# Attention of a fused embedding kernel: causal mask added by TensorE, row maximum read from PSUM, exponentials head by head, and routing of tokens spread over eleven steps

## The chip, the cores and the metric

One NeuronCore of a Trainium2 chip runs the whole kernel as one program. The metric is the device time in microseconds (us) of one execution; of several executions the median counts. PE is TensorE (matmuls), PEld its weight loads, DVE is VectorE, ACT is ScalarE, POOL is GpSimd, SP is SyncE, which issues DMAs.

## The reference, cut to what matters

A batch of 32 sequences, each of 93 tokens (16 image patches and 77 text tokens) with 192 features, is embedded and goes through a causal attention with 12 heads of 64, a second attention with 12 heads of 16 that has no mask, and a mixture of 8 experts of which each token takes the best two:

```python
scores = einsum('bqhe,bkhe->bhqk', q, k) / sqrt(64)
scores = where(causal, scores, -inf)
pattern = softmax(scores); z = einsum('bhqk,bkhe->bqhe', pattern, v)
h = h + z @ W_O + b_O                     # first attention
...
att = softmax(einsum('bhqd,bhkd->bhqk', q, k) * 16 ** -0.5)   # second
x = x + o @ proj_w + proj_b
...
logits = h2 @ gate_w + gate_b
wts, sel = top_k(logits, 2)               # routing
```

## The kernel before, in words

The program has three parts: text and image embedding (up to about 164 us of the trace), attention (164 to about 1085 us) and the experts. The change touches attention alone, except for the constants that POOL prepares and for the names of two banks.

A sequence is padded from 93 to 96 rows (SL = 96, S = 93). Its 12 heads are worked on in **units** of four heads (UH = 4), three units for the first attention (kind "a") and three for the second (kind "b"). Time is cut into **steps** t. `unit_at(t)` gives each step at most one unit; six steps (PER = 6) are one sequence: its three "a" units in the even places and the three "b" units of the sequence three before in the odd ones. Four sequences are a **group** (G = 4), so a **round** of 24 steps is one group; there are eight. All engines run the same loop `attn_steps` over t, each with its own body `step(t)`, and meet at semaphores. Within a step each engine does its pieces strictly in the order in which they are written.

For a unit, `scores(unit)` on PE (L1417, L1421) writes four heads' products into the two banks of `s_pair`. DVE adds the mask into an SBUF tile (L1155; `causal` for "a", `padded`, which only closes the three padding keys, for "b"), which frees `s_pair` by `score_out`, and takes the row maximum (L1158). POOL subtracts it (L728). One or more steps later ACT takes the exponential of all four heads at once (L878). Three steps after the scores (LAG_T = 3) PE transposes the four heads (L1434) into one of two `t_bank`s, ACT copies them out (L873), and four steps after (LAG_PV = 4) PE multiplies by v (L1448) into one of two `z_bank`s, from which DVE divides by the sum (L1181, L1184).

Between these, PE does **fills**, pieces of other work whose order is `fills_of(t)`: projections of the next group (`q`, `k`, `v`; six 384-column matmuls each, L1377), the output product `wo` (L1484), the transposes `zT`, `yT`, `z2T`, `h2T`, `qk2` and `v2` for the second attention, `pj` (L1508), and once a round `gate` (L1518) and `rank` (L1521, L1522). A fill takes the next of two banks (`g_bank`, `FILLS[label] % 2`) and waits until the fill two before it has been copied out. ACT copies out q, k, v and most others; DVE takes `wo`, `pj`, `gate`, `rank` and half of `nT`, computes the layer norms' statistics (L1025, L1132), and normalises (L1035, L1138); POOL computes the inverse roots (L709), adds rows, and scatters routed rows to memory (L772).

`AFTER` is a table that says how many steps after its sequence's start a piece is due; GATE = 52, RANK and SCATTER are numbers of steps in the same sense. In steps GATE to GATE + 3 of each round DVE runs `route(n, stage)`: 28 tiny operations on 96x32 or less, each waited for by the next (`link`), in four stages; a fifth follows one step after `rank`. In the first stages fall the statistics of the group after next (STATS0, steps 54 to 57).

## Time and profile before

| | us |
|---|---|
| median of 3 runs | 1427.52 (1423.44 to 1433.01) |
| the profiled execution's own time | 1430.81 |
| its span in the trace | 1429.0 |
| mean granted clock of TensorE | 0.807 |
| attention, first scores to the last rows of PE | 164 to about 1085 |

The span runs from the first to the last instruction; the execution's own time is 1.8 us more. A timeline gives start and length of instructions in us from the span's start, merged where they repeat. A window gives each engine's busy time in a stretch and the granted clock as a share of 2.4 GHz; the clock has two levels, 1.00 and 0.50 (1.2 GHz), and a value between is a mixture. The trace shows one fp32 matmul as two MATMUL instructions.

### The profile page before, as it was taken

How to read it: one execution, taken by the hardware profiler on the slowest of the kernel's cores; microseconds unless marked ns; L12 is line 12 of the kernel's file. 1: busy time of each engine (PE TensorE's matmuls, PEld its weight loads, DVE VectorE, ACT ScalarE, POOL GpSimd, SP SyncE). 2: the span in 40 equal slices, each digit the busy share in tenths (PEclk: the TensorE clock that was granted, in tenths of full speed). 3: DMA queues.
4: the chain of work that ended last, by engine and by line, in shares of the span. 5: the costliest groups of instructions: out<-in, count | busy, mean ns of one | idle time of the engine just before them, and what ended most of it. 6: DMA issues, size and time to landing. Idle time of an engine off the chain costs nothing.

```text
span 1429.0 us, 25987 instructions
## 1 busy us (share of the span) xinstructions
PE 1254.3 (88%) x8965; PEld 1122.9 (79%) x8965; DVE 723.7 (51%) x2017; ACT 519.8 (36%) x1211; POOL 463.6 (32%) x580
## 2 busy tenths in 40 slices
PE   2867999998999999999999999988982689999991
PEld 1656888887888888888888888877871689999991
DVE  4087256665356444546534643446453245555554
ACT  0333544553254334335434433423330223333330
POOL 5260133343343343235234324325344012112110
PEclk9888999997598569659758956756655699999996
DMA  8402000000000000000000000000003841111128
GB/s 173 85 20 58 1 9 2 10 8 11 6 13 10 9 13 14 9 9 15 4 7 12 10 1 13 14 0 14 14 9 77 192 126 39 42 40 41 42 60 244
DMA packets 62965, 52.58 MB, mean 37 GB/s; under 512 B 29071, under 2 KB 57220, under 8 KB 62869
## 3 DMA queue, kind: packets, MB, share of 16 engines
q1 hardware_dynamic: 42003, 35.90, 9.9%
q0 software_dynamic: 11024, 12.83, 3.4%
q10 hardware_dynamic: 9842, 2.57, 1.0%
q8 instruction: 60, 0.98, 0.3%
q14 instruction: 36, 0.29, 0.1%
HBM read 32.69 MB, written 18.48 MB: 36 GB/s over the span
## 4 chain that ended last, share of the span: by engine, by line
PE 75%; DVE 10%; DMA 5%; issue 3%; ACT 2%; POOL 2%; ACTq 1%; DVEq 0%; SPq 0%; POOLq 0%
PE bank L1377 14%; PE bank L1448 9%; PE s_pair L1551 9%; PE bank L1484 7%; PE bank L1563 7%; PE bank L1434 6%; PE bank L1495 5%; PE s_pair L1421 4%; PE s_pair L1417 4%; PE bank L1499 3%; DMA y_d<-y_row,xt 2%; POOL xs_d L772 1%; DVE txt_h L1015 1%; ACTq L795 1%; PE s_pair L1328 1%
## 5 line engine op out<-in xcount | busy, mean ns | idle before, releaser
L728 POOL TENSOR_TENSOR score<-score,smax 96x384 f32<-96x384 f32 x192 | 160.0, 833 | 422.4 <-DVE smax L1158 421.5
L1448 PE MATMUL bank<-v,eT 96*96 96x65 f32 (+1 forms) x1536 | 192.5, 270 | 1.0 <-ACT eT L873 0.8
L873 ACT COPY eT<-bank 96x384 f32<-96x384 f32 x192 | 91.3, 475 | 270.8 <-PE bank L1434 270.3
L1448 PEld LDWEIGHTS bank<-v,eT 96*96 96x96 f32 x1536 | 186.3, 203 | 3.5 <-issue 1.3
L1551 PE MATMUL s_pair<-xT,w_now 96*128 96x128 f32 (+1 forms) x1296 | 158.7, 280 | 3.2 <-DVE w_now L462 1.8
L1551 PEld LDWEIGHTS s_pair<-xT,w_now 96*128 96x128 f32 (+1 forms) x1296 | 156.5, 196 | 4.0 <-DVE xT L1267 4.0
L781 POOL DMA_INDIRECT y_d<-y_row,xt x54 | 51.9, 961 | 247.2 <-DVE y_row L1290 247.2
L1434 PE MATMUL bank<-ident,score 96*96 96x96 f32 x768 | 122.9, 293 | 3.0 <-ACT score L878 3.0
L1563 PE MATMUL bank<-w_now,hidT 128*128 128x192 f32 x648 | 115.9, 329 | 0.0
L1155 DVE TENSOR_TENSOR score<-s_pair,padded 96x384 f32<-96x384 f32 x96 | 52.9, 551 | 119.7 <-PE s_pair L1421 118.7
L709 POOL TENSOR_TENSOR ln_rstd<-ln_var,neg_half 96x1 f32<-96x1 f32 (+2 forms) x72 | 48.8, 678 | 193.4 <-DVE ln_var L1198 119.8
L1158 DVE TENSOR_REDUCE smax<-score 96x4 f32<-96x384 f32 x192 | 105.4, 549 | 6.6
L1155 DVE TENSOR_TENSOR score<-s_pair,causal 96x384 f32<-96x384 f32 x96 | 52.6, 548 | 110.9 <-PE s_pair L1417 110.4
L936 ACT ACTIVATE hidT<-s_pair 128x384 f32<-128x384 f32 x108 | 52.7, 491 | 150.8 <-PE s_pair L1551 150.8
L1563 PEld LDWEIGHTS bank<-w_now,hidT 128*128 128x128 f32 x648 | 105.3, 192 | 0.4
L1484 PE MATMUL bank<-wo,z1T 128*96 128x192 f32 x384 | 103.0, 440 | 0.5 <-ACT z1T L903 0.5
L878 ACT ACTIVATE score<-score 96x384 f32<-96x384 f32 x192 | 100.3, 522 | 5.2 <-POOL score L728 5.2
L1267 DVE TENSOR_SCALAR xT<-bank,g2col,b2col 96x128 f32<-96x128 f32 x108 | 39.2, 402 | 121.9 <-PE bank L1537 121.9
L1434 PEld LDWEIGHTS bank<-ident,score 96*96 96x96 f32 x768 | 79.2, 146 | 24.8 <-issue 9.5
L772 POOL DMA_INDIRECT xs_d<-rows,posi x64 | 85.3, 1333 | 24.4 <-issue 13.6
L1484 PEld LDWEIGHTS bank<-wo,z1T 128*96 128x96 f32 x384 | 84.2, 228 | 7.3 <-ACT kT L895 0.6
L1417 PEld LDWEIGHTS s_pair<-kT,qT 64*96 64x96 f32 x768 | 49.5, 194 | 36.5 <-issue 20.7
(240 smaller groups left out, 2340.1 us busy)
## 6 DMA issues: line engine op xcount, KB each, us to landing
experts_w<-in_L_ffn_w SPq DMA_DIRECT2D x16, 576.0 KB
xt<-xs_d SPq DMA_DIRECT2D x54, 97.0 KB, 1.9
r_d<-r_out SPq DMA_DIRECT2D x8, 279.0 KB
txt_d<-txt_h SPq DMA_DIRECT2D x22, 84.0 KB, 1.7
h_in<-txt_d SPq DMA_DIRECT2D x8, 231.0 KB
last_r<-r_d SPq DMA_DIRECT2D x3, 576.0 KB, 6.6
last_ya<-y_d SPq DMA_DIRECT2D x3, 576.0 KB, 8.7
last_yb<-y_d SPq DMA_DIRECT2D x3, 576.0 KB, 7.3
```

What stands on the lines that cost most here:

```text
L728: pool.tensor_tensor(score[:, k % 4], score[:, k % 4], smax[:, k % 4].unsqueeze(2).broadcast_to([SL, UH, SL]), ALU.subtract).then_inc(s["s ...
L772: pool.indirect_dma_start(out=xs_d, out_offset=bass.IndirectOffsetOnAxis(ap=posi[0:S, n % 2, choice, g:g + 1], axis=0), in_=rows[0:S, n % ...
L878: act.activation(score[:, k % 4], score[:, k % 4], ACT.Exp).then_inc(s["exp_done"], 1)
L1155: dve.tensor_tensor(score[:, k % 4].rearrange("p (r j) t -> p r (j t)", r=2), s_pair[0:SL, :, 0:2 * SL], (causal if unit[0] == "a" else pa ...
L1158: dve.tensor_reduce(smax[:, k % 4], score[:, k % 4], AX.X, ALU.max).then_inc(s["smax_done"], 1)
L1377: ins = pe.matmul(to, a.bitcast(F32R), b.bitcast(F32R), start=first and k == 0, stop=last and k == len(products) - 1)
L1417: ins = pe.matmul(to, qT[half, n % 2, 2 * u + j, own], kT[half, n % 2, 2 * u + j, own], start=True, stop=True)
L1434: ins = pe.transpose(t_bank[k % 2][0:SL, h * SL:(h + 1) * SL], score[:, k % 4, h, :], ident[0:SL, 0:SL])
L1448: ins = pe.matmul(z_bank[k % 2][0:SL, h * w:(h + 1) * w], eT[:, k % 2, at * SL:(at + 1) * SL], v, start=True, stop=True)
L1484: ins = pe.matmul(bank[0:SL, 0:D], z1T[:, c, :], wo[:, c, :], start=c == 0, stop=c == PAIRS - 1)
L1551: ins = pe.matmul(banks[2 + h][:, j * 128:(j + 1) * 128], w1_now[0:HALF + c, p % 2, c, first:first + 128], xT[0:HALF + c, p % 2, c, :], st ...
L1563: ins = pe.matmul(banks[6 + par][:, 0:D], hidT[:, par, c * 128:(c + 1) * 128], w2_now[:, par, c * D:(c + 1) * D], start=c == 0, stop=c == ...
```

## The change

- **Mask.** `causal` and the identity are rounded copies for TensorE (`causal_r`, `ident_r`, float32r). For an "a" unit PE first multiplies identity by mask into each bank of `s_pair` (two matmuls of 192 columns) and then adds the scores on top. Keys are cut to 93, so `padded` is gone.
- **Maximum.** DVE takes the negated maximum straight from `s_pair`, one instruction. The addition (L1155) and POOL's subtraction (L728) are gone.
- **Exponentials.** ACT takes them head by head, four instructions of 93 columns from `s_pair` with the negated maximum as bias. `s_pair` is free for the next scores only after these (`exp_done`).
- **Order.** PE's scores stand at the end of a step, where they stood at its start. Maximum and exponentials of a unit are one step behind its scores (LAG_MAX = 1), transposes two, products with v three.
- **Banks.** Fills go round four banks (RING = 4). Two come from `t_bank` and `z_bank`, which have one bank each now.
- **Who does what.** k and v are copied out by DVE and no longer by ACT; normalising into `n0` and `n1` is done by POOL and no longer by DVE.
- **Routing** is cut into stages 0 to 10, one each step; `rank` is due at GATE + 8 and the scatter at GATE + 11.

```diff
-LAG_T, LAG_PV = 3, 4
+LAG_MAX, LAG_T, LAG_PV = 1, 2, 3
+RING = 4
...
-AFTER = {"zT": 10, "wo": 11, "yT": 14, "qk2": 15, "v2": 16, "z2T": 28, "pj": 30, "h2T": 33}
+AFTER = {"zT": 9, "wo": 11, "yT": 14, "qk2": 15, "v2": 16, "z2T": 28, "pj": 30, "h2T": 33}
-EX, RANK, SCATTER = GATE + 2, GATE + 7, GATE + 9
+EX, RANK, SCATTER = GATE + 4, GATE + 8, GATE + 11
...
-        t_bank, z_bank = banks[4:6], banks[6:8]
-        g_bank = banks[0:2]
+        t_bank, z_bank = banks[4], banks[5]
+        g_bank = banks[0:2] + banks[6:8]
...
@@ POOL, step @@
-                    pool.wait_ge(s["smax_done"], k + 1)
-                    pool.tensor_tensor(score[:, k % 4], score[:, k % 4], smax[:, k % 4].unsqueeze(2).broadcast_to([SL, UH, SL]),
-                                       ALU.subtract).then_inc(s["shifted"], 1)
...
+                    pool.wait_ge(s["ln1_rstd"], q + 1)
+                    pool.tensor_scalar(n1[:, q % 2], h_res[:, q % (2 * G)], ln1["mv"][:, q % 2, 0:1], ln1["rstd"][:, q % 2, 0:1], ALU.subtract, ALU.mult).then_inc(s["ln1_n"], 1)
...
@@ ACT, step @@
-                unit = unit_at(t - LAG_T + 1)
+                unit = unit_at(t - LAG_MAX)
                 if unit:
                     k = ORDER[unit]
-                    act.wait_ge(s["shifted"], k + 1)
-                    act.activation(score[:, k % 4], score[:, k % 4], ACT.Exp).then_inc(s["exp_done"], 1)
+                    act.wait_ge(s["max_ready"], k + 1)
+                    at_least(act, s["et_done"], k - 1)
+                    for at in range(UH):
+                        ins = act.activation(score[:, k % 2, at, 0:S], s_pair[0:SL, at // 2, at % 2 * SL:at % 2 * SL + S], ACT.Exp, bias=nmax[:, k % 2, at:at + 1])
+                    ins.then_inc(s["exp_done"], 1)
...
@@ DVE, step @@
-                unit = unit_at(t)
+                unit = unit_at(t - LAG_MAX)
                 if unit:
                     k = ORDER[unit]
                     dve.wait_ge(s["score_done"], k + 1)
-                    at_least(dve, s["et_done"], k - 3)
-                    dve.tensor_tensor(score[:, k % 4].rearrange("p (r j) t -> p r (j t)", r=2), s_pair[0:SL, :, 0:2 * SL],
-                                      (causal if unit[0] == "a" else padded)[:].rearrange("p (r j) t -> p r (j t)", r=2), ALU.add).then_inc(s["score_out"], 1)
-                    dve.wait_ge(s["score_out"], k + 1)
-                    dve.tensor_reduce(smax[:, k % 4], score[:, k % 4], AX.X, ALU.max).then_inc(s["smax_done"], 1)
+                    at_least(dve, s["exp_done"], k - 1)
+                    dve.tensor_reduce(nmax[:, k % 2].rearrange("p (r j) -> p r j", r=2), s_pair[0:SL, :, 0:2 * SL].rearrange("p r (j t) -> p r j t", j=2)[:, :, :, 0:S],
+                                      AX.X, ALU.max, negate=True).then_inc(s["max_ready"], 1)
...
-                if n is not None and place < 4:
+                if n is not None and place < 11:
                     route(n, place)
...
@@ PE, scores and step @@
-                at_least(pe, s["score_out"], k)
+                at_least(pe, s["exp_done"], k)
+                if kind == "a":
+                    for r in range(2):
+                        pe.matmul(s_pair[0:SL, r, 0:2 * SL], ident_r[:].bitcast(F32R), causal_r[:].bitcast(F32R).rearrange("p a b -> p (a b)"), start=True, stop=False)
...
-                    at_least(pe, s["et_out"], k - 1)
+                    at_least(pe, s["et_out"], k)
...
-                    at_least(pe, s["z_out"], k - 1)
+                    at_least(pe, s["z_out"], k)
...
+                unit = unit_at(t)
+                if unit:
+                    scores(unit)
```

Three places show how the instructions move. The first is PE from the `gate` fill of the first routing (step 52) on. Before:

```order
L1518 MATMUL bank0<-wgate,h2T 96x8 x8
L1421 MATMUL s_pair<-k2T,q2T 96x96 x4
L1434 MATMUL bank5<-ident,score 96x96 x4
L1448 MATMUL bank6<-v2,eT 96x17 x4
L1484 MATMUL bank1<-wo,z1T 96x192 x6
L1417 MATMUL s_pair<-kT,qT 96x96 x4
L1434 MATMUL bank4<-ident,score 96x96 x4
L1448 MATMUL bank7<-v1,eT 96x65 x4
L1508 MATMUL bank0<-wp2,z2T 96x192 x2
```

The same place after the change:

```order
L1522 MATMUL bank6<-wgate,h2T 96x8 x8
L1415 MATMUL s_pair<-causal_r,ident_r 96x192 x2
L1421 MATMUL s_pair<-kT,qT 96x93 x4
L1435 MATMUL bank4<-ident,score 93x96 x4
L1452 MATMUL bank5<-v1,eT 96x65 x4
L1488 MATMUL bank7<-wo,z1T 96x192 x6
L1425 MATMUL s_pair<-k2T,q2T 96x93 x4
L1435 MATMUL bank4<-ident,score 93x96 x4
L1452 MATMUL bank5<-v2,eT 96x17 x4
L1512 MATMUL bank0<-wp2,z2T 96x192 x2
```

The scores (`s_pair`) of step 52 now follow the gate, with the mask's two matmuls ahead of them, those of step 53 follow `wo`; the banks of the fills go round four.

The second is DVE in step 54, from `pj` to the next read of `s_pair`. Before:

```order
L1203 TENSOR_TENSOR x2<-bank0,n1_pb 96x192
L1132 BN_STATS ln3_stats<-x2 96x6
L1134 BN_AGGR ln3_mv<-ln3_stats 96x2
L1206 TENSOR_SCALAR ln3_var<-ln3_mv 96x1
L1100 TENSOR_TENSOR rt_pick2<-rc_i2,from_end 96x32
L1101 TENSOR_TENSOR rt_sel<-rt_pick1,rt_pick2 96x32
L1103 COPY rt_before<-runsum 96x8
L1105 TENSOR_TENSOR rt_before<-rt_before,rt_sel 96x8 x3
L1106 TENSOR_TENSOR runsum<-rt_before,rt_sel 96x8
L1025 BN_STATS ln0_stats<-h_in 96x6
L1027 BN_AGGR ln0_mv<-ln0_stats 96x2
L1155 TENSOR_TENSOR score<-s_pair,padded 96x384
```

After:

```order
L1209 TENSOR_TENSOR x2<-bank0,n1_pb 96x192
L1140 BN_STATS ln3_stats<-x2 96x6
L1142 BN_AGGR ln3_mv<-ln3_stats 96x2
L1212 TENSOR_SCALAR ln3_var<-ln3_mv 96x1
L1192 TENSOR_SCALAR kT<-bank1,bk 128x384
L1095 SCALAR_TENSOR_TENSOR rt_rest<-rt_pick1,rt_logit 96x32
L1096 TENSOR_REDUCE rc_m2<-rt_rest 96x4
L1097 TENSOR_TENSOR rc_gap<-rc_m2,rc_m1 96x4
L1098 TENSOR_TENSOR rt_eq<-rt_rest,rc_m2 96x32
L1026 BN_STATS ln0_stats<-h_in 96x6
L1028 BN_AGGR ln0_mv<-ln0_stats 96x2
L1157 TENSOR_REDUCE nmax<-s_pair 96x4
```

The seven routing instructions before (L1100 to L1106; one row stands for three) became four (L1095 to L1098); the copy of k came in, and the read of `s_pair` is the maximum itself.

The third is ACT in one step and the start of the next. Before:

```order
L873 COPY eT<-bank5 96x384
L878 ACTIVATE score<-score 96x384
L908 ACTIVATE q2T<-bank1,parity 96x192 x2
L909 COPY k2T<-bank1 96x192
L895 ACTIVATE kT<-bank0,bk 128x384
L873 COPY eT<-bank4 96x384
L878 ACTIVATE score<-score 96x384
```

After:

```order
L879 COPY eT<-bank4 93x384
L886 ACTIVATE score<-s_pair,nmax 96x93 x4
L904 COPY z1T<-bank1 128x288
L904 COPY z1T<-bank7 128x288
L909 ACTIVATE q2T<-bank0,parity 96x192 x2
L910 COPY k2T<-bank0 96x192
L879 COPY eT<-bank4 93x384
L886 ACTIVATE score<-s_pair,nmax 96x93 x4
```

The copy of k left; the exponential became four instructions behind the copy of the transposed unit `eT`.

## Rows read from the trace of the kernel before

**Rows 1.** The page: busy shares, clock per slice of 35.7 us, chain by engine.

```profile
PE 1254.3 (88%) x8965; PEld 1122.9 (79%) x8965; DVE 723.7 (51%) x2017; ACT 519.8 (36%) x1211; POOL 463.6 (32%) x580
...
PEclk9888999997598569659758956756655699999996
...
PE 75%; DVE 10%; DMA 5%; issue 3%; ACT 2%; POOL 2%; ACTq 1%; DVEq 0%; SPq 0%; POOLq 0%
```

**Rows 2.** Windows of attention: length, busy us (count) of PE, PEld, DVE, ACT, POOL, clock, DMA.

```profile
164.00:222.30 58.30, 56.23 (x484) 49.12 (x484) 29.96 (x81) 29.47 (x66) 18.29 (x24) 1.00 0.02 6
222.30:308.60 86.30, 84.76 (x795) 74.71 (x794) 52.84 (x154) 46.51 (x112) 32.95 (x46) 1.00 0.02 5
308.60:904.30 595.70, 573.75 (x4094) 501.96 (x4094) 301.35 (x940) 237.32 (x573) 223.46 (x284) 0.75 0.04 10
904.30:1085.00 180.70, 156.91 (x1053) 136.15 (x1052) 90.22 (x299) 56.22 (x145) 71.94 (x92) 0.63 0.05 12
```

**Rows 3.** Windows inside the round 425.8 to 546.9, same columns.

```profile
446.00:453.00 7.00, 7.00 (x39) 5.88 (x35) 3.14 (x12) 0.90 (x2) 0.82 (x1) 0.51 0.00 0
453.00:459.80 6.80, 5.63 (x50) 4.96 (x48) 6.15 (x27) 3.05 (x7) 2.63 (x4) 1.00 0.00 0
459.80:487.00 27.20, 26.87 (x141) 24.14 (x142) 11.40 (x37) 8.98 (x22) 7.25 (x10) 0.50 0.05 12
493.90:524.60 30.70, 30.61 (x157) 26.29 (x158) 9.68 (x27) 10.25 (x25) 11.07 (x12) 0.50 0.05 10
```

**Rows 4.** Timeline of PE, clock at full: start, us, line, operation, shape, count.

```profile
201.01 2.12 PE L1484 MATMUL bank<-wo,z1T 128*96 128x192 f32 x12
...
225.01 0.58 PE L1421 MATMUL s_pair<-k2T,q2T 32*96 32x96 f32 x8
...
226.78 0.34 PE L1377 MATMUL bank<-nT,wk_lo 96*128 96x384 f32 x1
226.95 0.34 PE L1377 MATMUL bank<-nT_lo,wk_hi 96*128 96x384 f32 x1
...
227.74 0.58 PE L1417 MATMUL s_pair<-kT,qT 64*96 64x96 f32 x8
```

**Rows 5.** Timeline of PE through routing; in brackets the idle time before.

```profile
565.30 1.52 PE L1518 MATMUL bank<-wgate,h2T 96*96 96x8 f32 x16 [0.24 <-ACT v L917]
...
575.35 0.58 PE L1421 MATMUL s_pair<-k2T,q2T 32*96 32x96 f32 x8
...
579.48 0.96 PE L1417 MATMUL s_pair<-kT,qT 64*96 64x96 f32 x8 [1.32 <-DVE score L1155]
...
606.98 0.33 PE L1522 MATMUL bank<-rt_before,ones_first 96*96 96x32 f32 x2
...
611.06 0.44 PE L1377 MATMUL bank<-nT,wq_hi 96*128 96x384 f32 x1 [1.44 <-DVE rt_pos L1122]
```

**Rows 6.** Timeline of DVE in the same place.

```profile
574.02 0.55 DVE L1155 TENSOR_TENSOR score<-s_pair,causal 96x384 f32<-96x384 f32 x1
574.61 0.55 DVE L1158 TENSOR_REDUCE smax<-score 96x4 f32<-96x384 f32 x1
...
576.67 0.18 DVE L1100 TENSOR_TENSOR rt_pick<-rc_i,from_end 96x32 f32<-96x32 f32 x1
...
578.40 0.36 DVE L1025 BATCH_NORM_STATS2 ln_stats<-h_in 96x6 f32<-96x192 f32 x1
...
578.89 0.53 DVE L1155 TENSOR_TENSOR score<-s_pair,padded 96x384 f32<-96x384 f32 x1
```

**Rows 7.** Timeline of ACT, pairs of scaled copies from PSUM.

```profile
209.10 0.75 ACT L864 ACTIVATE yT<-bank,b1col,g1col 96x96 f32<-96x96 f32 x2 [0.60 <-PE bank L1489]
...
212.81 0.72 ACT L908 ACTIVATE q2T<-bank,parity 96x192 f32<-96x192 f32 x2 [0.46 <-PE bank L1495]
```

**Rows 8.** Groups by form: busy us, mean ns, idle before.

```profile
L728 POOL TENSOR_TENSOR score<-score,smax 96x384 f32<-96x384 f32 x192 | 160.0, 833 | 422.4 <-DVE smax L1158 421.5
```

**Rows 9.** Waits of PE, 164 to 1085: total us, times, longest.

```profile
PE bank L1499 <- ACT v L899: 3.2, 10, 0.3
```

More of the change, by code:

```diff
@@ L1143, in step @@
                         stats0(1, j)
-                    for j in range(G):
-                        normalise0(1, j)
-                    for pair in range(2):
-                        bank, free = filled(dve, "nT", 1, pair)
-                        rest_nT(bank, 1, pair).then_inc(free, 1)
-                    return
-                unit = unit_at(t)
+                unit = unit_at(t - LAG_MAX)
                 if unit:
```

117 lines of the change are left out of this document (61 added, 56 removed).

## The prediction

> **What bounds the kernel now.** I read the page first: PE is busy 88% of the span and carries 75% of the chain that ended last, DVE 10% of it, ACT and POOL 2% each [rows 1]. So time is won where PE does less, waits less, or runs faster. The line PEclk says that the last matters: the granted clock is 1.0 in some slices of attention and half that in others, while PE is busy all the time. I therefore cut attention into rounds of 24 steps, each begun by the scores of its first step [rows 2]. The reader is to compare two rows. The round 222.3 to 308.6 takes 86.3 us for 795 matmul instructions, 9.21 per us, at clock 1.00. The next five rounds take 595.7 us, 119.1 each, for 819 each, at clock 0.75. The work is nearly the same; the clock is not. What differs is that from the third round on a finished group is routed.
>
> The windows inside one such round [rows 3] show three low stretches. At 446.0 to 453.0 PE did 39 instructions in 7.0 us, at full pace worth 4.2 us: 2.8 us lost. At 459.8 to 487.0 it did 141 in 27.2 us, worth 15.3: 11.9 lost. At 493.9 to 524.6 it did 157 in 30.7 us, worth 17.0: 13.7 lost. The clock stays low for long after the cause has gone; it rises again when PE is in the dense `wo` piece.
>
> What PE did before each fall stands in the timeline of the following round, which has the same pattern [rows 5]. First come the sixteen `gate` matmuls with 8 columns each, 1.52 us. Second, PE idles 1.32 us because DVE has not read `s_pair`: the clock falls there. Third, PE idles 1.44 us because DVE has not emptied the bank of `rank`, and it falls again. DVE is late because of routing: between two reads of `s_pair`, 574.02 and 578.89, it needed 4.87 us, 1.73 of them for seven routing operations (576.67 to 578.40) [rows 6], and PE's lightest step at full clock is 2.73 us from scores to scores [rows 4].
>
> A check that these are the terms: five rounds are 5 x 86.3 = 431.5, plus gate and rank, 5 x 1.9 = 9.5 (1.52 and some 0.4, rows 5), plus the low stretches, 5 x 28.4 = 142, plus the waits, 5 x 2.8 = 14. That makes 597; the row has 595.7.
>
> **The change part by part.**
>
> *Rank and the four banks.* The third wait arises because with two banks the fill after next needs the bank that DVE empties only in its next step. With four banks this bank is needed two steps later, and DVE empties it one step after `rank`. The wait of 1.44 us goes, and with it the third low stretch. What is late next there is DVE's stage 9 of three or four short operations with a k or v copy, some 1.3 us after a projection of which 0.6 is covered by scores. I take nothing for it. Gain 5 x (13.7 + 1.4) = 75.5. The ring also takes away waits like that of PE for ACT's v copy, 3.2 us over all of attention [rows 9]; small, and I leave it out.
>
> *DVE's step 54, where the second wait arises.* From the 4.87 us go the addition (0.59 from its start to the maximum's) and seven routing operations (1.73). In come four such operations (0.9) and the copy of k (128x384 from PSUM; by the addition's row, 96x384 from PSUM, 0.55). That is 4.0 us from maximum to maximum. But `s_pair` now comes free later: after the maximum (0.55) and four exponentials instead of after one addition (0.55). The next scores can go some 4.0 + 0.55 + 1.15 + 0.1 = 5.8 us after the first maximum's start; the scores between them went at 1.8 at the earliest, and PE has 2.73 us of work after them: 1.8 + 2.73 = 4.5. A wait of some 1.2 us is left, where now it is 1.3. So what the cut into stages saves, the longer hold of `s_pair` takes back. Whether the clock still falls is the open point: the wait is a little shorter, and two mask matmuls make that stretch denser. I count the second stretch as kept in three rounds of five: gain 2 x 11.9 = 23.8, and 5 x 0.1 of the wait.
>
> *The gate piece* is the same and stands at the same place (first pair of orders in the section on the change). I keep the first stretch, 2.8 us each.
>
> New total of the five rounds: 431.5 + 9.5 + 5 x 2.8 + 5 x 1.2 + 3 x 11.9 = 496.7, so -99.0.
>
> *Mask on TensorE.* 96 "a" units x 2 matmuls of 192 columns in float32r. The trace has no float32r matmul that narrow. The lower end is the float32r piece of 384 columns, 0.17 us from start to start (226.78 and 226.95) [rows 4]; half of it is 0.09. The upper end is a full fp32 product of 192 columns, two instructions in `wo`: 2.12 us for six, 0.35 each [rows 4]. I take 0.09, as the type is that of the nearer row: 192 x 0.09 = 17 us, and keep 67 as the other end. It lies on PE, the bound, so all of it counts. Below nothing it cannot be.
>
> *Maximum and exponentials in an ordinary light step.* PE's own work from the end of scores to the next scores is 2.73 - 0.58 = 2.15 us [rows 4]. In that time DVE takes the maximum (0.05 + 0.55), ACT the copy of `eT` (it can start when the transposes end, 0.4 after the scores, and takes about 0.5), and then four exponentials. For these the nearest rows are pairs of scaled copies from PSUM: 0.75 for two of 96 columns with two operands per row, 0.72 for two of 192 columns with one [rows 7], where the second adds 0.31 to 0.33 to a first of 0.42. Four are 1.0 to 1.4; I take 1.15. The chain ends at 0.9 + 1.15 = 2.05: just hidden. The cover is thin, 0.1 us; if it is gone, each 0.1 us costs in some four of six steps, 32 times, 13 us. I take +4 us, ends 0 and 40.
>
> *POOL and DVE.* POOL's 192 subtractions (160.0 us, 833 ns each [rows 8]) and DVE's 192 additions (0.55 each, 105 us) go. Neither was waited for by PE outside the routing, since transposes stood three steps behind; they give nothing by themselves. POOL takes `n0` and `n1`, some 64 operations of less than 0.83 us, into the freed time. ACT loses 112 copies and gains four exponentials for one. PE has the scores and transposes one step nearer, two and three steps behind: `exp_done` of two steps ago is long there.
>
> *One bank each for transposes and z.* PE may not transpose before ACT copied out the unit before, one step earlier; in a full step of 2.7 us ACT has done that within 1 us. Nothing.
>
> *Tail, 904.3 to 1085.* 180.7 us at clock 0.63 [rows 2], light steps without projections, where at half clock PE's own work (about twice 1.7 us) still covers the chain of 2.6 us. The clock stays low. +4, ends -15 and +25.
>
> **The sum** against the profiled execution's own time: 1430.8 - 99.0 + 17 + 4 + 4 = 1356.8. That execution is 3.3 us over the median 1427.5, so the forecast for the median is 1353.5, said as 1354.
>
> **The rivals.**
>
> A. *The second stretch goes in every round.* For it: the wait is shorter and one step is denser. Against it: by my count the wait is nearly the old one, and each such wait in the trace was followed by a fall. 1354 - 3 x 11.9 = 1318. Kept in all five instead it would be 1378, inside the forecast.
>
> B. *Narrow float32r matmuls cost as full fp32 ones.* For it: the kernel shows this type only at 384 columns. Against it: the identical type at 384 columns runs at full rate. 192 x 0.26 = 50 more: 1404.
>
> C. *The change doesn't do what it says:* the clock keeps all three low stretches, as DVE and ACT together are as late as DVE alone was. For it: the thin covers above. Against it: the bank of `rank` is plainly not needed so soon. 1354 + 2 x 11.9 + 5 x 15.1 = 1453.
>
> D. *`s_pair` held by the exponentials stops PE in every light step (slower).* It is one pair of banks, and its next writer waits for four ACT instructions behind a copy. It decides from 1.25 us for the four on (2.15 less 0.9). At 1.5 us PE idles 0.25 us in four of six steps, 32 times: 32 us, and with a gap in nearly every step the low stretches of C stay: 1453 + 32 = 1485. For it: ACT's row of 0.75 for two. Against: overlap of neighbours in those rows.
>
> The Trainium skill has a rule for D: TensorE: Matmul & The Clock Gate, A second HAM failure mode: psum-queue depth-cycling, says that a kernel which goes round PSUM banks each iteration idles briefly between groups of matmuls so often that the clock swings between its two levels. By it the forecast would fall to D's number. The trace bears it out only in part: the round at clock 1.00 goes round banks in each step too, with 1.5 us of idle in 86.3 [rows 2].
>
> **How the numbers follow.** Forecast (1325 to 1390) 0.50, A 0.17, B 0.20, C 0.07, D 0.06. A measurement of this kernel tells about 1% from no change, 14 us: faster is below 1413, slower above 1442. The forecast and A are faster, and B in four of five cases (with all second stretches kept it is 1428): 0.83. C and D are slower except for a small part, 0.11; 0.06 is left between. The range reaches from A to B's upper case: 1312 to 1425, which leaves out C, D and what lies under A.
>
> **What would show it right or wrong.** In the changed profile a round from the third on should be near 99 to 110 us instead of 119, with clock 0.85 to 0.95; two low stretches at most, none after `rank`. PE's waits for DVE's rt_pos are gone; a wait of scores for ACT's exponentials of about 1 us stands in steps 55 or 56 of each round. The mask's matmuls are 0.09 us apart (B: 0.3). Rounds one and two are at clock 1.00 and 2 to 5 us longer. It is wrong if the clock falls in those first rounds, if four exponentials take over 1.25 us, or if the tail changes by more than 25 us.

## The result, and the profile after

The changed kernel takes 1294.0 us (median of 4 runs, 1286.9 to 1297.2), the one before 1425.9 beside it: a ratio of 0.906, with a 95% interval of 0.901 to 0.911. That is 132 us less, where I had forecast 74 less, and it lies under the low end of my range (1312). The median counts all executions of a kernel, the ratio only the fast ones (up to some 1.5% above its fastest), so the two can tell different things where the executions differ much.

The page of the changed kernel, the same lines as in [rows 1]:

```profile
PE 1136.8 (88%) x9157; PEld 1047.0 (81%) x9157; DVE 652.6 (51%) x1877; ACT 552.3 (43%) x1675; POOL 362.6 (28%) x448
...
PEclk9878899999999899999899986576556899999996
...
PE 72%; DVE 8%; DMA 7%; issue 6%; ACT 2%; POOL 2%; ACTq 1%; DVEq 1%; SPq 0%; POOLq 0%
```

PE has 192 instructions more and is busy 117 us less, at the same share of a shorter span. The clock line says why: the alternation of 5 to 7 and 9 that filled the middle of the line before is now a row of 8s and 9s, up to the tail of attention.

Windows of the changed kernel: the first two rounds of 24 steps, the five routed ones, and the tail of attention (length, busy us (count) of PE, PEld, DVE, ACT, POOL, clock, DMA share, GB/s). They answer to [rows 2].

```profile
155.40:218.00 62.60, 60.52 (x531) 55.14 (x530) 30.09 (x83) 32.66 (x102) 11.32 (x13) 1.00 0.00 1
218.00:304.60 86.60, 86.60 (x826) 79.65 (x824) 45.82 (x140) 50.28 (x171) 19.65 (x29) 1.00 0.02 5
304.60:395.20 90.60, 89.27 (x845) 81.30 (x844) 51.88 (x173) 51.12 (x174) 32.89 (x41) 1.00 0.06 14
395.20:491.80 96.60, 95.39 (x845) 86.49 (x844) 52.02 (x174) 51.27 (x174) 32.91 (x41) 0.93 0.06 14
491.80:582.50 90.70, 89.38 (x847) 81.38 (x846) 51.95 (x174) 51.19 (x174) 32.89 (x41) 1.00 0.06 14
582.50:676.90 94.40, 93.69 (x845) 85.81 (x844) 51.87 (x173) 51.20 (x174) 32.90 (x41) 0.95 0.05 11
676.90:765.50 88.60, 87.83 (x833) 79.62 (x831) 48.21 (x162) 50.33 (x171) 27.88 (x36) 1.00 0.05 12
765.50:946.00 180.50, 157.99 (x1047) 139.31 (x1046) 66.54 (x257) 71.55 (x241) 49.74 (x64) 0.61 0.05 12
```

The five routed rounds took 595.7 us before and take 460.9 now. The difference of the two profiled executions (1429.0 less 1290.8 is 138.2) is made up so: start of attention 8.6 earlier, rounds 0 and 1 together 4.6 longer, routed rounds 134.8 shorter, the tail 0.2 shorter, the experts' stage 0.8 longer. The 8.6 are nothing of the change: in the profiles of all kernels of this study attention starts between 152.6 and 164.0 us, the same kernel once at 153.9 and once at 160.6.

Of the five routed rounds three now run wholly at clock 1.00. One of the other two, cut at its low stretches (same columns):

```profile
409.30:412.60 3.30, 3.30 (x41) 3.10 (x40) 1.10 (x4) 1.36 (x4) 0.00 (x0) 1.00 0.02 5
412.60:416.00 3.40, 3.40 (x13) 2.93 (x11) 0.60 (x2) 0.81 (x4) 0.00 (x0) 0.50 0.01 2
416.00:426.30 10.30, 9.59 (x88) 8.30 (x86) 9.28 (x35) 4.11 (x13) 4.87 (x8) 1.00 0.04 7
426.30:436.50 10.20, 9.70 (x54) 8.69 (x52) 3.93 (x16) 4.38 (x16) 1.03 (x1) 0.50 0.08 23
436.50:491.80 55.30, 55.30 (x519) 50.31 (x518) 31.19 (x101) 31.09 (x108) 22.93 (x25) 1.00 0.05 12
```

Compare with [rows 3]. The second stretch is 10.2 us instead of 27.2, the third is gone. The one after the gate is 3.4 us instead of 7.0, but that is no gain in length: only one of the five rounds before had 7 us, the other four had 3.4, as the round after the one of [rows 3] shows:

```profile
569.00:572.40 3.40, 3.40 (x17) 2.63 (x15) 1.27 (x5) 0.00 (x0) 0.82 (x1) 0.50 0.00 0
```

What changed is that one round has it now instead of five. In all five rounds together the clock is low for 23.8 us (3.4 + 10.2 here, 10.2 in the round from 582.5); before it was low for 304.

PE's timeline of the changed kernel in that round: the gate, and the two scores before the second stretch (start, us, engine, line, operation, count, idle before and what ended it):

```profile
409.27 1.45 PE L1522 MATMUL bank<-wgate,h2T 96*96 96x8 f32 x16
...
423.58 0.58 PE L1425 MATMUL s_pair<-k2T,q2T 32*96 32x93 f32 x8 [0.64 <-ACT score L886]
...
427.17 0.64 PE L1415 MATMUL s_pair<-causal_r,ident_r 96*96 96x192 f32 x2 [0.50 <-ACT score L886]
```

The gate waits for nothing now; the scores wait for ScalarE's exponentials, 0.64 and 0.50 us, where they waited once, 1.32 us, for VectorE [rows 5]. The clock fell between the two. Four exponentials of one unit take 1.01 us on ScalarE's timeline in the same place.

What PE waits for between 155.4 and 765.5 is this and nothing else (us in total, times, longest); the waits for `rt_pos` and for the copies of q, k and v [rows 9] are gone:

```profile
PE s_pair L1425 <- ACT score L886: 2.7, 5, 0.6
PE s_pair L1415 <- ACT score L886: 2.3, 4, 0.6
PE bank L1435 <- ACT score L886: 1.9, 2, 1.1
```

### The profile page after: what moved, and what is told of

Same layout as the page of the kernel before. It is cut to its first block, busy times and chain, and to the rows that moved or that the text cites. A ratio compares the mean times of both kernels' runs of the same rounds, so it can differ in the third digit from the quotient of the medians.

```text
span 1290.8 us, 26831 instructions
## 1 busy us (share of the span) xinstructions
PE 1136.8 (88%) x9157; PEld 1047.0 (81%) x9157; DVE 652.6 (51%) x1877; ACT 552.3 (43%) x1675; POOL 362.6 (28%) x448
## 4 chain that ended last, share of the span: by engine, by line
PE 72%; DVE 8%; DMA 7%; issue 6%; ACT 2%; POOL 2%; ACTq 1%; DVEq 1%; SPq 0%; POOLq 0%
PE bank L1377 12%; PE s_pair L1558 9%; PE bank L1452 9%; PE bank L1435 7%; PE bank L1570 7%; PE bank L1488 5%; PE bank L1499 4%; PE s_pair L1421 4%; PE s_pair L1425 3%; DMA y_d<-y_row,xt 2%; PE s_pair L1415 2%; PE bank L1503 2%; POOL xs_d L778 2%; PE bank L1483 1%; DVE txt_h L1016 1%
## 5 line engine op out<-in xcount | busy, mean ns | idle before, releaser
L886 ACT ACTIVATE score<-s_pair,nmax 96x93 f32<-96x93 f32 x768 | 195.1, 338 | 51.5 <-DVE nmax L1157 51.5
L879 ACT COPY eT<-bank 93x384 f32<-93x384 f32 x192 | 91.3, 475 | 229.4 <-PE bank L1435 229.2
L1452 PE MATMUL bank<-v,eT 93*96 93x65 f32 (+1 forms) x1536 | 169.2, 250 | 1.5 <-DVE z L1182 1.0
L1157 DVE TENSOR_REDUCE nmax<-s_pair 96x4 f32<-96x372 f32 x192 | 103.3, 538 | 126.4 <-PE s_pair L1425 78.8
L1452 PEld LDWEIGHTS bank<-v,eT 93*96 93x96 f32 x1536 | 160.8, 179 | 4.1 <-issue 2.3
L1435 PE MATMUL bank<-ident,score 96*93 96x96 f32 x768 | 117.7, 280 | 6.3 <-ACT score L886 6.3
L1435 PEld LDWEIGHTS bank<-ident,score 96*93 96x93 f32 x768 | 85.5, 174 | 25.8 <-ACT score L886 8.6
L463 ACT COPY w_now<-experts_w 97x768 f32 x54 | 44.9, 832 | 62.7 <-DMA experts_w<-in_L_ffn_b 48.1
L1425 PEld LDWEIGHTS s_pair<-k2T,q2T 32*96 32x96 f32 x768 | 44.5, 174 | 26.0 <-issue 22.6
L1425 PE MATMUL s_pair<-k2T,q2T 32*96 32x93 f32 x768 | 60.8, 280 | 5.2 <-ACT score L886 5.2
```

The lines of the kernel that those rows point to most:

```text
L879: act.copy(eT[0:S, k % 2, :], t_bank[0:S, 0:UH * SL]).then_inc(s["et_out"], 1)
L886: ins = act.activation(score[:, k % 2, at, 0:S], s_pair[0:SL, at // 2, at % 2 * SL:at % 2 * SL + S], ACT.Exp, bias=nmax[:, k % 2, at:at + 1])
L1157: dve.tensor_reduce(nmax[:, k % 2].rearrange("p (r j) -> p r j", r=2), s_pair[0:SL, :, 0:2 * SL].rearrange("p r (j t) -> p r j t", j=2)[:, ...
L1425: ins = pe.matmul(to, q2T[strip, q % 2, j, c, :], k2T[strip, q % 2, c, 0:S], start=True, stop=True)
L1435: ins = pe.transpose(t_bank[0:S, at * SL:(at + 1) * SL], score[:, k % 2, at, 0:S], ident[0:SL, 0:SL])
L1452: ins = pe.matmul(z_bank[0:SL, h * w:(h + 1) * w], eT[0:S, k % 2, at * SL:(at + 1) * SL], v, start=True, stop=True)
```

## The experiments

Every kernel was timed beside the one before on the same chip (1425 to 1430 us). Times by stage are of each kernel's profiled execution, in us: start of attention, round 0, round 1, the five routed rounds, what follows, and in the last column how long the clock was low within the routed rounds. For `b_cut` the profiled execution was the longest of its four, 1339 us, so its row reads too high; so do those of `a_ring2`, `a_norm` and `a_mask2` (1373, 1325 and 1322). Those of `a_lump` and `b_both` were the shortest of their four (1318 and 1303). The same kernel, `after`, differs by 7 us in its two measurements, so I take no difference of that size between two rows for shown.

| kernel | median | ratio (95%) | start | r0 | r1 | routed | rest | low |
|---|---|---|---|---|---|---|---|---|
| before | 1426 | 1 | 164.0 | 58.3 | 86.3 | 595.7 | 524.7 | 304 |
| a_mask_only | 1457 | - | 158.9 | 66.6 | 90.2 | 604.4 | 534.8 | 273 |
| b_ring4 | 1375 | 0.964 (0.957-0.971) | 162.5 | 57.0 | 83.9 | 542.0 | 530.7 | 201 |
| b_cut | 1324 | 0.913 (0.903-0.922) | 162.4 | 58.2 | 86.3 | 513.7 | 516.7 | 133 |
| b_both | 1311 | 0.916 (0.909-0.923) | 154.0 | 57.0 | 83.9 | 478.5 | 527.4 | 72 |
| a_ring2 | 1362 | 0.951 (0.946-0.957) | 158.4 | 82.1 | 90.3 | 503.8 | 536.8 | 72 |
| a_lump | 1331 | 0.931 (0.922-0.941) | 152.9 | 62.6 | 86.6 | 483.2 | 531.0 | 65 |
| a_norm | 1314 | 0.918 (0.912-0.923) | 156.2 | 78.6 | 86.5 | 470.9 | 530.2 | 41 |
| a_nomask | 1297 | 0.910 (0.906-0.915) | 152.6 | 74.7 | 84.5 | 461.2 | 519.2 | 51 |
| after | 1294 | 0.906 (0.901-0.911) | 155.4 | 62.6 | 86.6 | 460.9 | 525.3 | 24 |
| a_same5 (after again) | 1301 | 0.915 (0.909-0.920) | 154.2 | 62.6 | 86.6 | 463.4 | 526.5 | 31 |
| a_mask2 | 1314 | 0.920 (0.914-0.925) | 162.9 | 64.4 | 88.7 | 464.3 | 539.2 | 7 |
| a_stats5 | 1289 | 0.902 (0.897-0.907) | 160.6 | 62.3 | 86.7 | 450.4 | 528.8 | 0 |

My theory after the result was that routing in eleven stages and the four banks between them end the low stretches. The rivals: that one of the two does it alone, that GpSimd's relief of VectorE does it, or that the mask's columns on TensorE do.

**One part taken out of the changed kernel.** `a_lump`, the old stages of routing, with the old due times:

```diff
-EX, RANK, SCATTER = GATE + 4, GATE + 8, GATE + 11
+EX, RANK, SCATTER = GATE + 2, GATE + 7, GATE + 9
...
-                if n is not None and place < 11:
-                    route(n, place)
+                if n is not None and place < 4:
+                    route(n, 2 * place)
+                    route(n, 2 * place + 1)
+                if n is not None and place == 8:
+                    route(n, 9)
+                    route(n, 10)
```

> The changed kernel with routing put back into its old steps: stages 0 and 1, 2 and 3, 4 and 5, 6 and 7 in four successive steps, 9 and 10 one step after rank, with the old EX, RANK and SCATTER. Theory R (cutting the routing is what keeps the clock up): DVE is again about 1 us later in steps 54 and 55, PE waits 1.5 to 2 us there, the long low stretch of some 27 us comes back in all five routed rounds, each 8 to 12 us longer: 1335 to 1355 us. Rival L (it is DVE's lighter load, without the addition and the normalising, that counts): waits under 1 us, at most one or two stretches more, under 1305 us.

Measured 1330.8 us (1318.1 to 1347.6), 37 over the changed kernel. Theory R is right in kind, with a shorter stretch than it had and a time just under its range. Every routed round has a second low stretch again (10.3, 23.9, 10.3, 10.2, 10.2 us); neither the one after the gate nor the third comes back. So with banks and masks in place the cut is worth 22 us in the routed rounds of the profile.

`a_ring2`, two banks for pieces:

```diff
-RING = 4
+RING = 2
```

> The changed kernel with two banks for the fills instead of four; the other two banks lie idle, transposes and z keep one each. Theory K (the four banks remove the wait around rank and the small waits ahead of gate): the low stretch after gate is back in all five routed rounds (+2.8 us each) and PE waits for rt_pos again, with or without a stretch behind it: 1294 + 14 + 5 x 1.5 = 1315, up to 1385 if the third stretch of 13.7 us is back each round. Rival: with rank's stage moved and fewer fills waiting on ACT two banks do as well, under 1300.

Measured 1362.2, 68 over: the dearest part to take out, and in the range of theory K. The old layout is not restored by it: transposes and z keep one bank each, two banks lie idle. The wait for `rt_pos`, which theory K expected back, does not come. The stretch after the gate is back in all five rounds (3.4 or 6.8 us), a second one of 23.9 us in two, and round 0, which has no routing, falls to clock 0.77 and takes 82.1 us instead of 62.6. PE's waits from 158.4 to 834.6 of this kernel, the first eight lines:

```profile
PE bank L1499 <- DVE nT_lo L1042: 3.0, 6, 0.5
PE bank L1499 <- DVE v L1196: 2.9, 8, 0.4
PE bank L1499 <- DVE kT L1192: 2.8, 6, 0.5
PE s_pair L1425 <- ACT score L886: 2.8, 5, 0.7
PE bank L1522 <- ACT qT L900: 2.5, 5, 0.5
PE bank L1370 <- ACT yT L870: 2.2, 6, 0.9
PE bank L1499 <- ACT qT L900: 2.1, 6, 0.4
PE s_pair L1415 <- ACT score L886: 2.0, 4, 0.6
```

The reader is to see many waits of under 0.6 us, each for a fill's bank that an engine empties one step too late. L1522, the gate's piece, now waits 0.5 us for the copy of q in each of the five rounds; in the changed kernel it waits for nothing.

`a_norm`, the normalising of `n0` and `n1` back on VectorE:

```diff
@@ POOL, step @@
-                    pool.wait_ge(s["ln1_rstd"], q + 1)
-                    pool.tensor_scalar(n1[:, q % 2], h_res[:, q % (2 * G)], ln1["mv"][:, q % 2, 0:1], ln1["rstd"][:, q % 2, 0:1], ALU.subtract, ALU.mult).then_inc(s["ln1_n"], 1)
...
@@ DVE, step @@
+                    at_least(dve, s["n1pb_ready"], q - 1)
+                    normalise(ln1, q, 0, n1[:, q % 2], h_res[:, q % (2 * G)]).then_inc(s["ln1_n"], 1)
```

> The changed kernel with n0 and n1 normalised by DVE again (32 + 32 operations of 0.4 to 0.8 us) instead of POOL. Theory R: one more operation on DVE in step 55 (n1, 0.4 us) and none in step 54; PE's waits in steps 55 and 56 grow by 0.1 to 0.5 us, 0 to 3 more low stretches of 10 us: 1295 to 1312. Rival L (DVE's load decides): stretches in all five routed rounds, above 1320.

Measured 1313.6, just above the range of theory R: 20 over the changed kernel's first measurement, 13 over its second (`a_same5`, whose interval meets this one's). PE waits for no normalised tile in either kernel, but from round 1 to the last routed round its scores wait 15 times for the exponentials, 7.3 us, where the changed kernel has 9 such waits, 5.0 us. The profiled execution is the longest, 32 us over the changed kernel's: 16.0 stand in round 0, at clock 0.76, and 10.0 in the routed rounds. The other three executions are 11 to 19 us shorter than this one, so the slow round 0 may be missing from them; no trace shows it.

`a_nomask`, the mask's two matmuls of each "a" unit left out (the causal mask isn't applied, so the kernel computes something else):

```diff
-                    for r in range(2):
-                        pe.matmul(s_pair[0:SL, r, 0:2 * SL], ident_r[:].bitcast(F32R), causal_r[:].bitcast(F32R).rearrange("p a b -> p (a b)"), start=True, stop=False)
...
-                            ins = pe.matmul(to, qT[half, n % 2, 2 * u + j, own], kT[half, n % 2, 2 * u + j, keys], start=False, stop=j == 1)
+                            ins = pe.matmul(to, qT[half, n % 2, 2 * u + j, own], kT[half, n % 2, 2 * u + j, keys], start=True, stop=True)
```

> The changed kernel without the mask's matmuls; the causal mask is left out of the computation and each score matmul starts its own group, all else is the same. If the mask is only a cost: 96 pairs at 0.27 us from start to start, 26 us less on PE at full clock, 1266 to 1275. If the mask's columns also help the clock (the stretch after gate, step 54): the gate's low stretch is back in some rounds and the gain is under 15 us, 1280 or more.

Measured 1296.9: 192 matmuls less, and nothing gained. The second theory has the time, but not the place: the clock is low in two second stretches of 23.9 us and in round 0, and after the gate only once, for 3.4 us. Windows of this kernel's rounds 0 and 1 (same columns as above):

```profile
152.60:227.30 74.70, 73.13 (x507) 65.14 (x507) 29.85 (x83) 32.69 (x102) 11.05 (x13) 0.77 0.00 1
227.30:311.80 84.50, 84.50 (x800) 76.45 (x800) 45.42 (x139) 50.66 (x170) 20.15 (x30) 1.00 0.02 5
```

Where the clock stays at 1.00 (round 1) the round is 2.1 us shorter. Round 0 is 12.1 us longer, since its clock is low for 34 us, though PE idles 1.6 us in it and 2.1 in the changed kernel's. In the routed rounds the clock is low for 51 us instead of 24. So in this profile the work that was saved came back as clock.

**One part added to the kernel before.** `b_cut`, the routing's eleven stages alone:

```diff
-EX, RANK, SCATTER = GATE + 2, GATE + 7, GATE + 9
+EX, RANK, SCATTER = GATE + 4, GATE + 8, GATE + 11
...
-                if n is not None and place < 4:
+                if n is not None and place < 11:
                     route(n, place)
-                n, place = group_at(t, RANK + 1)
-                if n is not None and place == 0:
-                    route(n, 4)
```

> The kernel before with one part of the change alone: the routing in eleven stages (one per step) instead of five, nothing else. In the kernel before each of the five routed rounds holds three stretches at 1.2 GHz, about 7, 27 and 31 us long; at half the clock they cost half their length. Theory R (the cut by itself ends the second and third stretches, which begin where the scores wait for VectorE): about 29 us a round and 5 rounds, so 1285 to 1310. Theory I (cut and banks work only together, since what one leaves still starves TensorE): the second stretch becomes shorter but the third stays, 10 to 15 us a round, so 1355 to 1385. Theory K (the banks did it, the cut does nothing without them): 1415 to 1430.

Measured 1324.0, between theories R and I, which is four fifths of the whole gain. But its four executions took 1295.6, 1312.1, 1336.0 and 1339.1, and the ratio, 0.913, is 125 us, in the range of theory R; by its interval it cannot be told from the whole change (0.906). In its longest execution the gate's stretch stays in every round (6.8 us), the second is in three (17 to 21 us instead of 27) and begins late in a fourth (13.7), the third is in two (13.7 instead of 31). PE's wait for `rt_pos` is gone, without a third or fourth bank.

`b_ring4`, the four banks alone:

```diff
-        t_bank, z_bank = banks[4:6], banks[6:8]
-        g_bank = banks[0:2]
+        t_bank, z_bank = banks[4], banks[5]
+        g_bank = banks[0:2] + banks[6:8]
...
-                at_least(pe, s[f"fill_free{FILLS[label] % 2}"], FILLS[label] // 2)
+                at_least(pe, s[f"fill_free{FILLS[label] % 4}"], FILLS[label] // 4)
...
-                    at_least(pe, s["z_out"], k - 1)
+                    at_least(pe, s["z_out"], k)
```

> The kernel before with four banks in turn for the pieces, one for the transposed scores and one for z, nothing else. Theory K (four banks end the stretch after the gate and the third one, both of which begin where a piece waits for its bank to be emptied): (7 + 31) / 2 = 19 us a round, 5 rounds, so 1325 to 1345. Theory I (with the routing in lumps the scores still wait 1.3 us and the second stretch stays and runs into the third): 1375 to 1405. Theory R (the routing's waits set all three stretches, banks nothing): 1415 to 1430.

Measured 1375.3, theory I. The gate's stretch is gone in four rounds of five, the third shrank to 10.2 us in two rounds and is gone in two, but the second stays in all: 24 to 27 us in four, and in one it has grown together with the third into 68. Its wait for `rt_pos` is gone too. Round 1, at clock 1.00 in both, is 2.4 us shorter than before: the small waits for q, k and v. The single bank for z brings a new wait, though: PE waits 19.8 us in all, 17 times, for VectorE to empty it (L1448 <- DVE z).

`b_both`, both edits:

> The kernel before with both, eleven routing stages and four banks for pieces; mask still added by VectorE, maximum from there, two exponentials of two heads, normalising on VectorE. Against the changed kernel it lacks the mask on TensorE, the exponentials per head and the normalising on GpSimd; taking the last away from the changed kernel cost about 20 us (1314). Theory S (mask, maximum and exponentials give nothing by themselves, as I forecast): as that kernel less the masks' work, 1290 to 1320, and in its profile a routed round of 87 to 95 us. Theory M (TensorE's added columns, and the shorter work of VectorE in each step, hold the clock at 2.4 GHz, so without them low stretches stay in most routed rounds): 1335 to 1380, a routed round of 98 to 110 us.

Measured 1311.1, in the range of theory S for the time, of neither for the rounds (95.7 us a round). The ratio, 0.916, is no better than that of the cut alone, 0.913. (The expectation has the old exponentials wrong: they are one instruction for all four heads, L878, 0.52 us.) Here too PE waits for VectorE to empty the one z bank, between 154.0 and 773.4:

```profile
PE bank L1452 <- DVE z L1191: 11.8, 12, 1.3
PE bank L1452 <- ACT eT L873: 2.4, 5, 0.6
```

In the changed kernel this wait is gone from the same stretch. The mask's additions (105 us of VectorE's time) are gone too, which may be why; no run separates them from the new order of the steps.

`a_mask_only`, the mask on TensorE, the maximum from the scores' banks and the exponentials per head. It is the changed kernel with the edits of `a_lump`, `a_ring2` and `a_norm` together, its table of due times among them (the order of the steps, k and v copied out by VectorE, and one bank each for transposes and z stay as changed):

```diff
-RING = 4
+RING = 2
...
-EX, RANK, SCATTER = GATE + 4, GATE + 8, GATE + 11
+EX, RANK, SCATTER = GATE + 2, GATE + 7, GATE + 9
```

> One part of the change alone: the mask added by TensorE, the maximum read from the scores' banks and one exponential a head, with the routing in its old five stages, two banks for pieces and all normalising on VectorE. Theory P (as I forecast: the masks' 17 us, the exponentials' 4, nothing given back): 1440 to 1452. Theory M (TensorE's added columns and VectorE's shorter steps hold the clock up, some of the 7, 27 and 31 us stretches go): 1380 to 1415. Theory B (ScalarE, with four exponentials of 1.0 us instead of two of 1.15, empties the two banks later, as the changed kernel on two banks at 1362 against the cut alone at 1324 suggests): 1455 to 1490.

Measured 1457.0 against 1425.0, in the range of theory B. But the four executions took 1422.9, 1456.6, 1457.4 and 1469.3, no interval is given, and the first is no slower than the kernel before. So it is shown that this part alone gains nothing, and not that it makes the kernel slower. In the execution of 1456.6, PE's waits from 158.9 to 920.1, the first eight lines:

```profile
PE bank L1380 <- DVE rt_pos L1120: 6.6, 5, 1.3
PE s_pair L1428 <- ACT score L878: 6.2, 5, 1.4
PE s_pair L1418 <- ACT score L878: 4.8, 7, 0.8
PE bank L1502 <- DVE nT_lo L1034: 3.0, 6, 0.5
PE bank L1502 <- DVE kT L1188: 2.8, 6, 0.5
PE bank L1525 <- ACT qT L892: 2.5, 5, 0.5
PE bank L1373 <- ACT yT L862: 2.2, 6, 0.9
PE bank L1502 <- DVE v L1192: 2.1, 8, 0.4
```

Scores wait up to 1.4 us for the exponentials, and fills wait for banks as in `a_ring2`.

**Two tests of what is left.** `a_mask2` issues each mask product twice:

```diff
+                        pe.matmul(s_pair[0:SL, r, 0:2 * SL], ident_r[:].bitcast(F32R), causal_r[:].bitcast(F32R).rearrange("p a b -> p (a b)"), start=True, stop=True)
                         pe.matmul(s_pair[0:SL, r, 0:2 * SL], ident_r[:].bitcast(F32R), causal_r[:].bitcast(F32R).rearrange("p a b -> p (a b)"), start=True, stop=False)
```

> The changed kernel with each mask product issued twice (the second writes over the first, so the result is the same): 192 more matmuls, 26 us at 0.135 us each, all ahead of scores. Theory M (the mask's columns hold the clock at 2.4 GHz, which is why leaving them out gained nothing: 61 us more of low clock in the attention steps, and why doubling should clear the 23.8 us that are left): 26 less 12, so 1303 to 1311, and no low stretch in the routed rounds. Theory C (they cost what they take and the clock is no matter of theirs): 1317 to 1323. Theory W (they run in time in which TensorE waits for ScalarE's exponentials anyway): 1292 to 1298.

Measured 1314.4, 13 over the changed kernel beside it (`a_same5`, 1301.0, itself above the 1290 to 1298 that I expected). It lies between theories M and C, and the two intervals meet. The price in my expectation was wrong. It came from 0.27 us between the start of the first mask matmul and the first score, which holds the change-over to the scores as well. Round 1, at clock 1.00 in both, got 2.1 us longer by 24 matmuls: 0.087 us each, and leaving them out saved the same 2.1. The direction of theory M holds where it can be seen: five routed rounds should be 10 us longer by the work and are 0.9 longer, with the clock low for 6.8 us instead of 31. The two profiled executions differ by 26 us, most of it elsewhere: 8.7 are the start of attention, and 12.7 stand behind the routed rounds (539.2 against 526.5). These are clock as well: the tail of attention, here up to PE's product of `runsum`, runs at 0.55 for 199.9 us, where it runs at 0.60 for 184.9 in `a_same5`.

`a_stats` and `a_stats5` are one kernel, the changed one with the next group's statistics begun five steps later and GpSimd's normalising of them three steps later:

```diff
-RES, STATS0, NORM0, TURN0 = 2, 6, 12, 20
+RES, STATS0, NORM0, TURN0 = 2, 11, 15, 20
```

> The changed kernel with the next group's layer norm statistics on VectorE begun five steps later, its GpSimd normalising three steps later, so that they fall behind the routing's steps rather than among them. Theory V (what is left of the low clock in the routed rounds, 3.4 + 10.2 + 10.2 us, comes from VectorE being crowded in the routing's steps, where the maxima are 3.7 us apart): the stretches go, 8 to 14 us less, 1280 to 1287. Rival E (the scores wait for the four exponentials on ScalarE whatever VectorE does, so the stretches stay): within 4 us of 1294. Rival L (the later statistics make the first pieces of the next group wait): 1300 or more.

> The same kernel as a_stats (statistics of the next group five steps later), timed in five rounds beside the changed kernel. Its profile had no low stretch in the routed rounds, where the changed kernel had 23.8 us of them. Theory V: 8 to 12 us (0.6 to 0.9%) below the changed kernel's median. Rival N (the changed kernel's runs vary so much in their low stretches that the profiled one was no measure; the medians differ by under 4 us): no difference that can be told.

> The changed kernel itself once more, on the same chip as a_stats5 and in as many rounds, so that the two can be compared: 1290 to 1298, its clock 0.88 to 0.90 in most executions.

Measured 1290.3 the first time, and the second 1289.4 against 1301.0 for the changed kernel itself: 11.7 us less, with intervals of the two ratios that do not meet (0.897 to 0.907, 0.909 to 0.920). Theory V. In both its profiles the clock is 1.00 through all five routed rounds (450 us). VectorE's timeline of the changed kernel, the maxima around the second stretch and one pair of statistics between them:

```profile
418.11 0.54 DVE L1157 TENSOR_REDUCE nmax<-s_pair 96x4 f32<-96x372 f32 x1
...
421.38 0.36 DVE L1026 BATCH_NORM_STATS2 ln_stats<-h_in 96x6 f32<-96x192 f32 x1
421.77 0.18 DVE L1028 BATCH_NORM_AGGREGATE ln_mv<-ln_stats 96x2 f32<-96x6 f32 x1
421.87 0.52 DVE L1157 TENSOR_REDUCE nmax<-s_pair 96x4 f32<-96x372 f32 x1
...
425.55 0.52 DVE L1157 TENSOR_REDUCE nmax<-s_pair 96x4 f32<-96x372 f32 x1
```

and the same maxima in `a_stats`:

```profile
414.59 0.54 DVE L1157 TENSOR_REDUCE nmax<-s_pair 96x4 f32<-96x372 f32 x1
...
417.86 0.54 DVE L1157 TENSOR_REDUCE nmax<-s_pair 96x4 f32<-96x372 f32 x1
...
420.87 0.54 DVE L1157 TENSOR_REDUCE nmax<-s_pair 96x4 f32<-96x372 f32 x1
```

3.76 and 3.68 us apart in the one, 3.27 and 3.01 in the other. The statistics stand between a set of scores and its maximum, the exponentials stand behind the maximum, and the next scores behind these. That these statistics, and not the normalising on GpSimd that moved with them, hold the clock up is argued from this; no run moves one of them alone.

## Why the prediction was wrong

The direction and the place were right: the time is won in the five routed rounds, by clock, and the stages and banks win it. The size was wrong by 60 us, and the failed step is the term for the low stretches that stay in those rounds: 5 x 2.8 + 3 x 11.9 = 49.7 us lost by my sum, 11.9 by the profile. Both their number and their length were too large. By its terms:

- *The gate's stretch* I kept in all five rounds, 14 us. It came once, 3.4 us long, 1.7 us lost. Part of this is a misreading: I took the 7 us of one round for all five, where four have 3.4, so only 10 us were there to keep. For the rest, I argued that the gate piece is the same, and overlooked what was gone ahead of it. PE's timeline of the kernel before, at the gate of the round from 425.8:

```profile
442.91 0.89 PE L1499 MATMUL bank<-wqkv,yT 96*96 96x192 f32 x4 [0.42 <-ACT qT L891]
...
444.20 1.52 PE L1518 MATMUL bank<-wgate,h2T 96*96 96x8 f32 x16 [0.24 <-ACT v L917]
```

  Two waits for banks, 0.42 and 0.24 us, stood there, and I had put such waits aside as small. With two banks the gate waits (0.5 us in `a_ring2`) and the stretch comes in each round; `b_ring4` has it in one. But `a_mask_only`, on two banks and with that wait, has it in one round only, and `b_both`, on four banks, has it in four rounds. So banks are a part of the answer, and the rest of it stays open. Off by 12.3.
- *The second stretch* I kept in three rounds at the old 11.9 us lost. It came in two, and was 10.2 us long instead of 27, so 10.2 us lost for 35.7. My wait was nearly right (1.2 us forecast; 0.64 and 0.50 measured, in two scores one after the other), and so were 4.0 us from maximum to maximum (3.76) and 1.15 us for the exponentials (1.01). The mistake was to carry over the length of a low stretch from another kernel. In the profiles of the kernels on four banks the length goes with the mask's matmuls more than with the cut: `a_nomask` has two second stretches of 23.9 us; `a_lump`, with the masks and the old routing, has four of 10.2 or 10.3 and one of 23.9. On two banks (`a_ring2`) it is 23.9 with the masks too. Off by 25.5. `a_stats` shows how near the edge is: 0.5 to 0.7 us less between two maxima, and no stretch at all.
- *The third stretch and the rank's wait* went, as forecast. That this was the four banks' doing was half right: `b_ring4` and `b_cut` each end the wait for `rt_pos` alone, and `a_ring2` has no third stretch on two banks. Each of the two edits suffices for the wait.
- *The small waits for q, k and v copies* I left out. They are worth 2.4 us a round at full clock (86.3 to 83.9), 12.0 us in five. This is why round 1 did not become 2 to 5 us longer, as I had said, but 0.3: the masks took 2.1 of it back.
- *The mask* at 0.09 us a matmul, 17 us: right (0.087). Rival B, 0.35, is out. What I had not seen is that this work can come back as clock: taken out it gained nothing (`a_nomask`), and doubled it cost the routed rounds 0.9 us instead of 10 (`a_mask2`, though the whole kernel was 13 longer).
- *The exponentials* at 4 us: what the masks leave of round 1 against `b_ring4` is 0.6 us, 5 over eight rounds by estimate. Right in size.
- *GpSimd's part gives nothing by itself:* probably wrong, `a_norm` is 13 to 20 us slower. I asked only whether PE waits for the normalised tiles, and not whether VectorE, with this work on it, takes the maxima later, behind which stand the exponentials that the scores wait for.
- *The tail:* +4 forecast, 180.5 for 180.7 us measured.

The terms of the miss in the routed rounds, 12.3 + 25.5 + 12.0 and 1.0 for the waits (5.0 us where I had 6), are 50.8. The forecast for those rounds, masks and exponentials included, was 86 less; measured are 134.8 less, 48.8 more than that. The profiled executions miss the forecast by 64 us in all (1356.8 to 1292.6); the other 15 are the earlier start, 8.6, which is no work of the change, the tail, 4.2, and smaller ones.

Rival A (the second stretch gone everywhere, 1318) was nearest in time, and even it did not go far enough, as it kept the gate's stretch and the small waits. Rival C did not come. Rival D did not come. Nearest to it is `a_mask_only`, where 12 scores, not those of every light step, wait for the exponentials, 11 us in all; in its profiled execution PE idles 29 us in the routed rounds, and the clock is 0.77 there against 0.97 with 5 us of idle in the changed kernel. On that pair of rows the trace agrees with the Trainium skill (TensorE: Matmul & The Clock Gate, A second HAM failure mode: psum-queue depth-cycling), which tells of a measured kernel that idles briefly between groups of matmuls as it goes round its banks and swings between the two clock levels. Idle is not the whole of it, since `a_mask_only` idles 4.4 us in round 0 at clock 1.00, and `a_nomask` idles less in round 0 than the changed kernel and runs there at 0.77 against 1.00.

What each part is worth depends on the others. The cut is worth 106 us on the kernel before by the medians, 125 by the ratio, and 37 as the last part; the four banks 55 as the first and 68 as the last, but nothing that can be told when only the cut is there (ratios 0.913 and 0.916); the mask part alone gains nothing and may cost 32, and `b_both` against `a_norm` (1311 and 1314) shows it even. No single order of adding them up is the true one. Two parts were never taken out: the new order of the steps, and the copies of k and v moved to VectorE. What each is worth stays open.

## What to carry to other kernels

Where the granted clock falls in a pattern, list the low stretches and what stands ahead of each, and count waits of a few tenths of a microsecond on the way to them, not only the last and longest. Near the edge at which the clock falls, gains don't add up term by term: thinning the bound engine's work buys little, and moving other engines' work away from the thin steps (here one line that moves statistics by five steps and their normalising by three) can buy more than its own time. Before a low stretch is carried into a forecast, ask not only whether it still begins but how soon the denser steps behind it end it.

## What I had not expected of the hardware

- Leaving out matmuls can gain nothing in time: without 192 of them at 0.087 us the median stays (1297 against 1294), and in the profile the clock is low for 85 us of attention's first seven rounds instead of 24.
- The clock differs from one execution of a kernel to the next where it is near that edge. `b_cut` took 1295.6 us at a mean granted clock of 0.902 and 1339.1 at 0.864; the changed kernel had its second stretch in two routed rounds in one profile and in three, one of them the same, in the next. A profile of such a kernel is one draw. `a_stats`, which left the edge, shows 450.3 and 450.4 us for its routed rounds.
- With 60 normalising operations moved from GpSimd to VectorE round 0 ran at 0.76 in the profiled execution, with PE's own instructions unchanged. Which of VectorE's operations does it, and whether it does so in every execution, stays open.
- A change can move the clock long after its own place. Behind the routed rounds, in the tail of attention up to the product of `runsum`, `a_ring2` takes 195.5 us at clock 0.57 and the changed kernel 183.9 at 0.61; the tail of `a_mask2` is longer in the same way.
